# A graph layer with residual and norm: new head order of the loads, norms of a quarter in six tiles, a split last tile

## The chip, the cores and the metric

The kernel runs on one core of one Trainium2 chip. The metric is the device time of one execution in microseconds (us). The program is in Bass: each engine has an instruction list of its own, and semaphores order the lists against each other. TensorE is PE in the profile, VectorE is DVE, ScalarE is ACT, GpSimd is POOL and SyncE is SP.

## The reference

```python
mask = adj > 0
head = mask / max(sqrt(sum(mask * mask, axis=-1)), 1e-12)
inc = adj + head                       # 4096 x 4096, fp32
edge = (inc @ x) / sum(inc, axis=-1)   # x is 4096 x 256, fp32
z = x + edge
out = (z - mean(z)) / sqrt(var(z) + 1e-5)      # per row
```

Every row of adj needs the count of its positive entries before `inc` is known, and the matrix product has to keep fp32 accuracy. The adjacency matrix is 67 MB, x is 4 MB.

## The kernel before

The 4096 rows of adj are worked in 32 tiles of 128 rows. A tile lies in SBUF as 128 partitions by four quarters of 1024 columns (`raw`), in two slots `s`, even and odd tiles. x is loaded once in four pieces (`load_x(0)` to `load_x(3)`; chunks 0-7, 8-15, 16-23, 24-29) and two chunks of their own (`x_native`).

For each quarter q of a tile t the chain is:

1. SP loads the quarter with four DMAs (`load_quarter`, L154). From tile 2 on it first waits until VectorE has read the quarter of tile t-2 in the slot.
2. ACT `sign_quarter` (L235) sums the signs of a quarter.
3. PE sums the four partition groups with a small matmul: `sum_quadrants` (L1070) for the whole tile at once, or `sum_early` (L1049) for one quarter at once.
4. VectorE turns sums to counts: `count_of` (L659) or, by the quarter, `count_early` (L653).
5. POOL takes the power -0.5: `norm_of` (L496) for a tile, `norm_early` (L535) by the quarter. `norm_of` also does the power of the variance of the tile five before it (in tile t the one of tile t-4 in the same slot), for the final norm. `rstd_of` (L500) does a variance alone.
6. ACT `scale_quarter` (L246) writes raw times norm to PSUM, VectorE `inc_quarter` (L671) adds the mask-weighted part and `transpose_quarter` (L687) transposes 32x32 blocks to `incT`.
7. From tile 2 on `incT` is split in two fp32r parts: the high one by ACT (`round_quarter`, L257, quarters 0, 2, 3) or POOL (L530, quarter 1), the low one by POOL (`low_quarter`, L516).

The PE then does a tile's products: two chunks unsplit (L1075), 30 with the high part (L1124, 512 columns) and 30 with the low part (L1133, 256 columns). Tiles 0 and 1 are done unsplit (`unsplit_chunks`, L1075, four passes in fp32), so that the PE can start before x is split. Before them stand warm-up matmuls (L1080) whose result nothing uses.

After a tile's products VectorE computes y (`y_first` L719, `y_second` L724), the statistics (L729, L734, L738) and `shift_of` (L747); ACT `normalise` (L266) writes the result and SP stores it. `native_products(t)` waits for the y of tile t-2, whose PSUM bank it reuses.

The order on each engine is written out by hand for tiles 0 to 9; tiles 10 to 27 come from a loop over pairs, and the last tiles are written out again. `EARLY = 4` is the number of tiles whose norm is taken by the quarter. An engine takes its list strictly in that order, so a wait of one instruction holds all behind it.

## Time and profile before

| | us |
|---|---|
| median of 3 runs | 413.46 (413.26 to 413.9) |
| the profiled execution | 412.91 |
| span of its profile | 411.1 |
| PE busy in the span | 390.0 (95%) |
| ACT busy in the span | 373.6 (91%) |
| VectorE busy in the span | 361.5 (88%) |
| POOL busy in the span | 343.7 (84%) |
| HBM read and written | 75.50 MB and 4.19 MB |

The span runs from the first instruction to the last event of the trace; 1.8 us of the execution lie outside it. Busy times of one engine are shares of the whole span. Four engines over 80% busy means that the sum over the span does not tell which one sets the pace: stretches of the run have to be read one by one.

### The profile page before, as it was taken

What the parts mean: (1) busy time and instruction counts of PE and PEld (TensorE: products, weight loads), DVE (VectorE), ACT (ScalarE), POOL (GpSimd) and SP (SyncE); (2) the same over time, 40 slices, a digit from 0 to 9 for tenths busy, and PEclk for the clock granted to TensorE, in tenths of its full rate; (3) what the DMA queues carried; (4) which work ended last, traced back from release to release, by engine and by line L of the source; (5) the groups of instructions that cost most, each with busy time, mean ns of one, the idle gap of its engine ahead of it and who ended that gap; (6) DMA issues with size and microseconds to landing.
All of it is one profiled execution on the core that took longest, in us unless ns stands there. A gap on an engine that the chain in (4) does not pass through costs nothing.

```text
span 411.1 us, 8801 instructions
## 1 busy us (share of the span) xinstructions
PE 390.0 (95%) x2216; PEld 342.5 (83%) x2216; DVE 361.5 (88%) x750; ACT 373.6 (91%) x512; POOL 343.7 (84%) x214
## 2 busy tenths in 40 slices
PE   0789999999999999999999999999999999999994
PEld 0778888788888888888888888888888888888884
DVE  0799798999999999999999999999999999999922
ACT  4975999999999999999999999999999999998421
POOL 2210589898999999999999999999999999999960
PEclk9999999999999999999999999999999999999999
DMA  8999996776767766677666666777676666670010
GB/s 232 259 235 257 269 266 171 219 219 183 229 193 209 212 204 192 211 215 217 195 211 202 197 205 192 205 214 219 197 213 197 198 209 185 208 211 26 26 53 26
DMA packets 36178, 79.94 MB, mean 194 GB/s; under 512 B 9536, under 2 KB 17728, under 8 KB 36160
## 3 DMA queue, kind: packets, MB, share of 16 engines
q1 hardware_dynamic: 35776, 78.68, 66.7%
q10 hardware_dynamic: 384, 1.05, 0.9%
q8 instruction: 8, 0.13, 0.1%
q14 instruction: 10, 0.08, 0.1%
HBM read 75.50 MB, written 4.19 MB: 194 GB/s over the span
## 4 chain that ended last, share of the span: by engine, by line
PE 53%; ACT 6%; issue 5%; DVE 4%; POOL 1%; DMA 1%; SPq 0%; POOLq 0%; ACTq 0%; DVEq 0%
PE edge L1124 32%; PE edge L1133 17%; PE edge L1075 4%; ACT scaled L246 2%; DVE inc L671 2%; ACT inc_split L257 2%; ACT sign_out L235 2%; DVE incT L687 1%; POOL inc_split L516 1%; PE sums L1070 1%; DMA raw<-in_adj_dram 1%; ACT rows L266 0%; SPq L154 0%; POOL small L500 0%; DVE rows L719 0%
## 5 line engine op out<-in xcount | busy, mean ns | idle before, releaser
L516 POOL TENSOR_TENSOR inc_split<-incT,inc_split 128x960 fp32r<-128x960 f32 x120 | 269.2, 2267 | 5.3 <-ACT inc_split L257 2.1
L1124 PE MATMUL edge<-x_split,inc_split 128*128 128x512 f32 (+1 forms) x930 | 222.4, 392 | 0.9 <-ACT inc_split L257 0.9
L1124 PEld LDWEIGHTS edge<-x_split,inc_split 128*128 128x128 f32 x930 | 168.0, 188 | 34.7 <-ACT inc_split L257 2.7
L671 DVE SCALAR_TENSOR_TENSOR inc<-raw,scaled 128x1024 f32<-128x1024 f32 x128 | 154.5, 1208 | 4.9 <-ACT scaled L246 4.4
L687 DVE STREAM_TRANSPOSE incT<-inc 128x1024 f32<-128x1024 f32 x128 | 156.3, 1230 | 0.7
L246 ACT ACTIVATE scaled<-raw,small 128x1024 f32<-128x1024 f32 x128 | 141.2, 1106 | 4.8 <-POOL small L535 3.3
L235 ACT ACTIVATE sign_out<-raw 128x1024 int8<-128x1024 f32 x128 | 133.6, 1045 | 1.3 <-DMA raw<-in_adj_dram 1.3
L1133 PEld LDWEIGHTS edge<-x_split,inc_split 128*128 128x128 f32 x900 | 112.0, 191 | 2.4
L1133 PE MATMUL edge<-x_split,inc_split 128*128 128x256 f32 x900 | 113.1, 283 | 0.0
L257 ACT CAST inc_split<-incT 128x960 fp32r<-128x960 f32 x90 | 86.2, 983 | 0.3 <-DVE incT L687 0.2
L535 POOL TENSOR_TENSOR small<-small 128x1 f32<-128x1 f32 x16 | 8.8, 552 | 38.6 <-DVE small L653 38.6
L496 POOL TENSOR_TENSOR small<-small 128x5 f32<-128x5 f32 x28 | 32.9, 1176 | 8.4 <-DVE small L659 7.9
L266 ACT ACTIVATE rows<-rows,small 128x256 f32<-128x256 f32 x32 | 19.2, 601 | 20.6 <-DVE small L747 20.6
L1075 PE MATMUL edge<-x_native,incT 128*128 128x256 f32 x128 | 33.6, 383 | 1.9 <-DVE incT L687 1.1
L530 POOL TENSOR_SCALAR inc_split<-incT 128x960 fp32r<-128x960 f32 x30 | 30.1, 1003 | 0.8 <-PE edge L1124 0.8
L1075 PE MATMUL edge<-x_stage,incT 128*128 128x256 f32 x120 | 28.3, 386 | 0.0
L1075 PEld LDWEIGHTS edge<-x_native,incT 128*128 128x128 f32 x128 | 21.9, 190 | 4.4 <-DVE incT L687 2.7
L719 DVE SCALAR_TENSOR_TENSOR rows<-edge,small,rows 128x256 f32<-128x256 f32 x30 | 14.3, 478 | 12.6 <-PE edge L1133 10.5
L1075 PEld LDWEIGHTS edge<-x_stage,incT 128*128 128x128 f32 x120 | 22.0, 190 | 3.2 <-DMA x_stage<-in_x_dram 0.6
L235 ACT ACTIVATION_READ_ACCUMULATOR sign_out<-raw 128x1 f32 x128 | 24.1, 188 | 0.0
L1049 PEld LDWEIGHTS sums<-small,quad_sum 128*128 128x128 f32 x28 | 5.5, 221 | 12.8 <-issue 7.1
L1049 PE MATMUL sums<-small,quad_sum 128*128 128x1 f32 x28 | 5.1, 252 | 11.7 <-ACT sign_out L235 11.7
(37 smaller groups left out, 136.3 us busy)
## 6 DMA issues: line engine op xcount, KB each, us to landing
raw<-in_adj_dram SPq DMA_DIRECT2D x504, 128.0 KB, 2.6
rows<-in_x_dram SPq DMA_DIRECT2D x32, 128.0 KB, 2.1
out_dram<-rows SPq DMA_DIRECT2D x32, 128.0 KB, 1.7
x_stage<-in_x_dram SPq DMA_DIRECT2D x12, 256.0 KB, 10.4
raw<-in_adj_dram ACTq DMA_DIRECT2D x8, 128.0 KB, 5.2
x_stage<-in_x_dram SPq DMA_DIRECT2D x4, 192.0 KB, 14.6
x_native<-in_x_dram SPq DMA_DIRECT2D x4, 64.0 KB, 5.9
```

The lines of the kernel that those rows point to most:

```text
L235: nc.scalar.activation(sign_out[:, q % 2, :], raw[:, s, q, :], ACT.Sign, scale=SIGN_SCALE, bias=SIGN_BIAS, accum_out=part_sums[:, s, 1, q: ...
L246: nc.scalar.mul(scaled[q % 2][:, :], raw[:, s, q, :], norm[:, s, q:q + 1]).then_inc(scaled_ready, 1)
L257: nc.scalar.copy(hi_of(s, q), incT[:, s, 0:SPLIT, q, :]).then_inc(hi_by_act, 1)
L266: nc.scalar.activation(y[:, s, :], y[:, s, :], ACT.Identity, scale=norm_rstd[:, s, G:G + 1], bias=shift[:, s:s + 1]).then_inc(result_ready, 1)
L496: nc.gpsimd.tensor_tensor(norm_rstd[:, s, :], count_var[:, s, :], powers[:, :], ALU.pow).then_inc(norm_ready, 1)
L516: nc.gpsimd.tensor_tensor(lo_of(s, q), incT[:, s, 0:SPLIT, q, :], hi_of(s, q).bitcast(fp32), ALU.subtract).then_inc(lo_by_pool, 1)
L530: nc.gpsimd.tensor_scalar(hi_of(s, q), incT[:, s, 0:SPLIT, q, :], 1.0, 1.0, ALU.mult, ALU.mult).then_inc(hi_by_pool, 1)
L671: nc.vector.scalar_tensor_tensor(inc[:, q, :], raw[:, s, q, :], 0.0, scaled[q % 2][:, :], ALU.is_gt, ALU.add, accum_out=part_sums[:, s, 0, ...
L687: nc.vector.transpose(incT[:, s, :, q, :].rearrange("p (b l) j -> p b l j", l=2), inc[:, q, :].rearrange("p (b j l) -> p b l j", j=SQ, l=2 ...
L1075: return nc.tensor.matmul(edge[s][:, 0:D], incT[:, s, b, :, :].rearrange("p q j -> p (q j)"), x_of_b, start=start, stop=stop)
L1124: last = nc.tensor.matmul(edge[s][:, c0:c1], inc_split[s][:, 0, b, :, :].rearrange("p q j -> p (q j)"), x_split[:, b, :, :].rearrange("p h ...
L1133: last = nc.tensor.matmul(edge[s][:, D:2 * D], inc_split[s][:, 1, b, :, :].rearrange("p q j -> p (q j)"), x_split[:, b, 0, :], start=False ...
```

## The change

It does the following.

- SP issues two quarters of raw tile 2 ahead of x's pieces 2 and 3, the other two behind them.
- `EARLY` goes from 4 to 6: tiles 4 and 5 get their norms by the quarter. The final norm's power for tiles 0 and 1 is a `rstd_of` of its own.
- VectorE normalises tiles 0 to 3 itself (one `tensor_scalar` on 128x256); `shift_of` and ACT's `normalise` start at tile 4.
- The last tile's low products go to the other PSUM bank. `y_last` takes the high part while they run, and adds the low part after. VectorE normalises the last tile (`normalise_last`), and its store waits on a semaphore of its own. `rstd_of(28)`, `rstd_of(29)` and `shift_of(29)`, `shift_of(30)` stand earlier.
- Four of 21 warm-up matmuls are gone, and the others are spread anew.
- The orders of tiles 0 to 13 on ACT, POOL, VectorE and PE are written anew; the loop starts at tile 14. PE takes 10 chunks of tile 1 before x's piece 2 is needed.

```diff
-    EARLY = 4
+    EARLY = 6
@@ SP
             load_x(0)
             load_x(1)
+            load_quarter(2, 0, 0, True)
+            load_quarter(2, 0, 1, True)
             load_x(2)
             load_x(3)
-            for k in range(G):
-                load_quarter(2, 0, k, True)
+            load_quarter(2, 0, 2, True)
+            load_quarter(2, 0, 3, True)
...
-            for t in range(TILES - 2, TILES):
-                store(t, t % 2)
+            store(TILES - 2, 0)
+            sp.wait_ge(last_ready, 1)
+            sp.dma_start(out_rows[TILES - 1], y[:, 1, :]).then_inc(stored[1], 16)
@@ ACT (start; the rest of tiles 0 to 13 is ordered anew too)
             def normalise(t, s):
-                act.wait_ge(shift_ready, t + 1)
+                act.wait_ge(shift_ready, t - 3)
...
             sign_early(0, 0)
+            sign_early(0, 1)
             scale_early(0, 0)
-            sign_early(0, 1)
+            scale_early(0, 1)
             sign_early(0, 2)
             sign_early(0, 3)
-            scale_early(0, 1)
             scale_early(0, 2)
+            sign_early(1, 0)
             scale_early(0, 3)
-            sign_early(1, 0)
...
-            scale_quarter(4, 0, 0)
-            scale_quarter(4, 0, 1)
-            normalise(0, 0)
+            scale_early(4, 1)
...
-            normalise(31, 1)
@@ POOL
             norm_early(3, 2)
+            low_quarter(2, 0, 3, reuse=False)
             norm_early(3, 3)
-            low_quarter(2, 0, 3, reuse=False)
+            round_quarter(3, 1, 1, staged=True)
+            rstd_of(0, 0)
             low_quarter(3, 1, 0)
-            round_quarter(3, 1, 1, staged=True)
-            norm_of(4, 0)
+            norm_early(4, 0)
             low_quarter(3, 1, 1)
+            norm_early(4, 1)
+            norm_early(4, 2)
             low_quarter(3, 1, 2)
+            norm_early(4, 3)
             low_quarter(3, 1, 3)
             round_quarter(4, 0, 1)
-            norm_of(5, 1)
+            norm_early(5, 0)
+            norm_early(5, 1)
+            rstd_of(1, 1)
             low_quarter(4, 0, 0)
+            norm_early(5, 2)
             low_quarter(4, 0, 1)
             low_quarter(4, 0, 2)
+            norm_early(5, 3)
             low_quarter(4, 0, 3)
@@ VectorE
+            def normalise_by_dve(t, s):
+                if t < EARLY - 4:
+                    dve.wait_ge(rstd_ready, t + 1)
+                else:
+                    dve.wait_ge(norm_ready, t + 5 - EARLY)
+                nc.vector.tensor_scalar(y[:, s, :], y[:, s, :], mean_var[:, s, 0:1], norm_rstd[:, s, G:G + 1],
+                                        ALU.subtract, ALU.mult).then_inc(result_ready, 1)
+
+            def y_last(t, s, u):
+                dve.wait_ge(hi_used, t - FIRST_SPLIT + 1)
+                dve.wait_ge(xres_in[s], 16 * (u + 1))
+                dve.wait_ge(stored[s], 16 * u)
+                after(t, 2)
+                step(nc.vector.scalar_tensor_tensor(y[:, s, :], edge[s][:, D:2 * D], rdeg[:, :], xres,
+                                                    ALU.mult, ALU.add))
+                after(t, 3)
+                nc.vector.scalar_tensor_tensor(y[:, s, :], edge[s][:, 0:D], rdeg[:, :], y[:, s, :],
+                                               ALU.mult, ALU.add).then_inc(last_part, 1)
+                dve.wait_ge(edge_ready, t + 1)
+                dve.wait_ge(last_part, 1)
+                nc.vector.scalar_tensor_tensor(y[:, s, :], edge[1 - s][:, 0:D], rdeg[:, :], y[:, s, :],
+                                               ALU.mult, ALU.add).then_inc(y_ready, 1)
+
+            def normalise_last(t, s, u):
+                dve.wait_ge(rstd_ready, 6)
+                dve.wait_ge(stored[s], 16 * u)
+                nc.vector.tensor_scalar(y[:, s, :], y[:, s, :], mean_var[:, s, 0:1], norm_rstd[:, s, G:G + 1],
+                                        ALU.subtract, ALU.mult).then_inc(last_ready, 1)
...
             statistics(2, 0)
-            shift_of(1, 1)
+            inc_quarter(5, 1, 0)
             mean_variance(2, 0)
-            inc_quarter(5, 1, 0)
+            normalise_by_dve(1, 1)
...
-            shift_of(28, 0, alone=1)
+            shift_of(28, 0, alone=3)
+            shift_of(29, 1, alone=4)
...
-            shift_of(29, 1, alone=2)
+            shift_of(30, 0, alone=5)
             degree(31, 1)
             inverse_degree(31, 1)
-            y_first(31, 1, 15)
-            y_second(31, 1)
+            y_last(31, 1, 15)
             statistics(31, 1)
             mean_variance(31, 1)
             variance_eps(31, 1)
-            shift_of(30, 0, alone=3)
-            shift_of(31, 1, alone=4)
+            normalise_last(31, 1, 15)
@@ PE
                 pe.wait_ge(lo_by_pool, G * t_split + G)
+                lo_out = edge[s][:, D:2 * D]
+                if last_tile:
+
+                    pe.wait_ge(y_ready, t)
+                    lo_out = edge[1 - s][:, 0:D]
...
-            unsplit_chunks(0, 0, 0, 18, {4: lambda: sum_early(1, 3)})
-            unsplit_chunks(1, 1, 0, 2)
-            unsplit_chunks(0, 0, 18, B)
+            unsplit_chunks(0, 0, 0, 16, {1: lambda: sum_early(1, 3)})
             sum_degree(0, 0)
...
+            unsplit_chunks(1, 1, 0, 10, {4: lambda: sum_early(2, 0)})
+            unsplit_chunks(0, 0, 16, 18)
+            sum_early(2, 1)
+            unsplit_chunks(1, 1, 10, 11)
+            unsplit_chunks(0, 0, 18, 31)
+            unsplit_chunks(1, 1, 11, 12)
+            unsplit_chunks(0, 0, 31, B)
...
+            tile(2, 0, {("native", 1): lambda: sum_early(3, 2), ("hi", 10): lambda: sum_early(3, 3),
+                        ("lo", 3): lambda: sum_early(4, 0), ("lo", 16): lambda: sum_early(4, 1),
+                        ("lo", 27): lambda: sum_early(4, 2)}, first=True)
+            tile(3, 1, {("native", 0): lambda: sum_degree(2, 0), ("hi", 0): lambda: sum_early(4, 3),
+                        ("hi", 15): lambda: sum_early(5, 0), ("hi", 20): lambda: sum_early(5, 1),
+                        ("hi", 26): lambda: sum_early(5, 2), ("lo", 4): lambda: sum_degree(3, 1)})
```

## Rows read from the trace of the kernel before

**Rows 1.** Busy time by stretch: start:end, length, busy (count) by engine, PEclk, DMA.

```profile
24.02:54.27 30.25, 30.25 (x147) 26.02 (x147) 27.28 (x37) 23.82 (x30) 8.96 (x10) 1.00 1.05 258
54.27:78.77 24.50, 23.72 (x141) 21.00 (x140) 21.92 (x47) 24.45 (x35) 20.91 (x14) 1.00 0.82 222
78.77:162.81 84.04, 82.84 (x470) 71.17 (x471) 80.27 (x173) 84.04 (x118) 80.67 (x45) 1.00 0.69 204
162.81:393.72 230.91, 230.91 (x1343) 204.62 (x1341) 215.97 (x458) 223.02 (x307) 222.72 (x121) 1.00 0.63 187
```

**Rows 2.** Timeline of ScalarE in the loop: start, length, engine, line, operation.

```profile
241.41 0.60 ACT L266 ACTIVATE rows<-rows,small 128x256 f32<-128x256 f32 x1
241.92 1.88 ACT L257 CAST inc_split<-incT 128x960 fp32r<-128x960 f32 x2
243.70 1.11 ACT L246 ACTIVATE scaled<-raw,small 128x1024 f32<-128x1024 f32 x1
244.75 1.04 ACT L235 ACTIVATE sign_out<-raw 128x1024 int8<-128x1024 f32 x1
```

**Rows 3.** Timeline of TensorE where tiles 4, 10 and 11 begin, with waits.

```profile
78.77 1.10 PE L1075 MATMUL edge<-x_native,incT 128*128 128x256 f32 x4 [0.78 <-DVE rows L724]
151.47 3.03 PE L1124 MATMUL edge<-x_split,inc_split 128*128 128x256 f32 x13 [0.70 <-ACT inc_split L257]
162.81 1.03 PE L1075 MATMUL edge<-x_native,incT 128*128 128x256 f32 x4
```

**Rows 4.** ScalarE's last rounding of tile 11, from its timeline.

```profile
161.07 1.88 ACT L257 CAST inc_split<-incT 128x960 fp32r<-128x960 f32 x2
```

**Rows 5.** Timeline of the start: VectorE, weight load, ScalarE.

```profile
13.91 1.22 DVE L671 SCALAR_TENSOR_TENSOR inc<-raw,scaled 128x1024 f32<-128x1024 f32 x1 [0.20 <-ACT scaled L246]
24.02 0.73 PEld L1075 LDWEIGHTS edge<-x_native,incT 128*128 128x128 f32 x4 [1.31 <-DVE incT L687]
31.13 1.25 DVE L687 STREAM_TRANSPOSE incT<-inc 128x1024 f32<-128x1024 f32 x1
33.20 1.90 ACT L262 CAST x_split<-x_stage 128x2048 fp32r<-128x2048 f32 x1 [2.05 <-DMA x_stage<-in_x_dram]
54.02 0.98 ACT L257 CAST inc_split<-incT 128x960 fp32r<-128x960 f32 x1
```

**Rows 6.** TensorE, timeline: chunks of tile 1, two records each, sums between.

```profile
44.31 2.40 PE L1075 MATMUL edge<-x_stage,incT 128*128 128x256 f32 x10
46.69 4.13 PE L1075 MATMUL edge<-x_stage,incT 128*128 128x256 f32 x18
50.80 2.40 PE L1075 MATMUL edge<-x_stage,incT 128*128 128x256 f32 x10
```

**Rows 7.** Warm-up matmuls, timeline, early and later.

```profile
13.38 4.19 PE L1080 MATMUL edge<-quad_sum 128*128 128x128 f32 x18
18.77 1.36 PE L1080 MATMUL edge<-quad_sum 128*128 128x128 f32 x10
```

**Rows 8.** Groups by line: busy, mean ns, idle before and releasers.

```profile
L535 POOL TENSOR_TENSOR small<-small 128x1 f32<-128x1 f32 x16 | 8.8, 552 | 38.6 <-DVE small L653 38.6
L496 POOL TENSOR_TENSOR small<-small 128x5 f32<-128x5 f32 x28 | 32.9, 1176 | 8.4 <-DVE small L659 7.9 <-ACT inc_split L257 0.4
L246 ACT ACTIVATE scaled<-raw,small 128x1024 f32<-128x1024 f32 x128 | 141.2, 1106 | 4.8 <-POOL small L535 3.3 <-DVE inc L671 1.3 <-POOL small L496 0.2
L659 DVE TENSOR_SCALAR small<-sums 128x4 f32<-128x4 f32 x28 | 4.5, 159 | 11.4 <-PE sums L1070 11.4
```

**Rows 9.** Timeline of the end, after the last product.

```profile
405.46 0.48 DVE L719 SCALAR_TENSOR_TENSOR rows<-edge,small,rows 128x256 f32<-128x256 f32 x1 [7.42 <-PE edge L1133]
405.98 0.48 DVE L724 SCALAR_TENSOR_TENSOR rows<-edge,small,rows 128x256 f32<-128x256 f32 x1
408.06 0.21 DVE L747 TENSOR_SCALAR small<-small 128x1 f32<-128x1 f32 x1 [0.54 <-POOL small L500]
408.31 0.60 ACT L266 ACTIVATE rows<-rows,small 128x256 f32<-128x256 f32 x1 [0.15 <-DVE small L747]
```

More of the change, by code:

```diff
@@ new lines, in _ @@
+            inc_quarter(10, 0, 2)
+            y_first(8, 0, 4)
+            count_of(11, 1)
+            y_second(8, 0)
+            inc_quarter(10, 0, 3)
+            transpose_quarter(10, 0, 2)
+            shift_of(7, 1)
+            statistics(8, 0)
+            transpose_quarter(10, 0, 3)
+            mean_variance(8, 0)
+            inc_quarter(11, 1, 0)
+            variance_eps(8, 0)
+            transpose_quarter(11, 1, 0)
+            degree(9, 1)
+            inc_quarter(11, 1, 1)
+            transpose_quarter(11, 1, 1)
@@ new lines, in _ @@
+            inc_quarter(11, 1, 2)
+            inverse_degree(9, 1)
+            count_of(12, 0)
+            transpose_quarter(11, 1, 2)
+            inc_quarter(11, 1, 3)
+            shift_of(8, 0)
+            y_first(9, 1, 4)
+            transpose_quarter(11, 1, 3)
+            y_second(9, 1)
+            inc_quarter(12, 0, 0)
+            statistics(9, 1)
+            transpose_quarter(12, 0, 0)
+            mean_variance(9, 1)
+            inc_quarter(12, 0, 1)
+            variance_eps(9, 1)
@@ new lines, in _ @@
+            inc_quarter(12, 0, 2)
+            degree(10, 0)
+            transpose_quarter(12, 0, 1)
+            inverse_degree(10, 0)
+            count_of(13, 1)
+            y_first(10, 0, 5)
+            transpose_quarter(12, 0, 2)
+            y_second(10, 0)
+            inc_quarter(12, 0, 3)
+            shift_of(9, 1)
+            statistics(10, 0)
+            transpose_quarter(12, 0, 3)
+            inc_quarter(13, 1, 0)
+            mean_variance(10, 0)
+            inc_quarter(13, 1, 1)
@@ L919, in _ @@
+            variance_eps(11, 1)
+            with dve.Fori(7, PAIRS - 2) as u:
                 inc_quarter(2 * u, 0, 0)
@@ L1152, in _ @@
             warm_up()
+            sum_early(1, 0)
             warm_up()
@@ L1194, in _ @@
                 t = TILES - 2 + s
-                tile(t, s, {SUMS_AT: lambda: sum_quadrants(t, s, signs=False)})
+                tile(t, s, {SUMS_AT: lambda: sum_quadrants(t, s, signs=False)}, last_tile=(s == 1))
 _INS = ["x", "adj"]
```

356 lines of the change are left out of this document (224 added, 132 removed).

## The prediction

> **What bounds the kernel now.** I read the busy times by stretch first [rows 1]. From 162.81 to 393.72 TensorE is busy for all of 230.91 us. That is 20 tiles, so a tile costs 11.54 us there, and nothing shortens it in this change. From 54.27 to 162.81 nine tiles take 108.54 us; nine times 11.54 is 103.9. So 4.7 us are lost between tile 2 and tile 11, and the reader is to see in the same rows who loses them: ScalarE is busy 84.04 of 84.04 us in 78.77 to 162.81, while TensorE is at 82.84, VectorE at 80.27 and GpSimd at 80.67.
>
> Then I read the timeline of ScalarE for one tile [rows 2]. Starts lie 0.51 us behind a normalise, 1.78 behind two roundings (0.89 each), 1.05 behind a scale; a sign takes 1.04. A tile is 4 signs, 4 scales, 3 roundings and a normalise: 4.16 + 4.20 + 2.67 + 0.51 = 11.54 us. ScalarE needs as much for a tile as TensorE, so it never catches up by itself: a lag at tile 3 lasts until something is taken from its list. TensorE's waits show the lag [rows 3]: tile 10's high products stand 0.70 us behind ScalarE's rounding, tile 4 stands 0.78 us behind y of tile 2. From tile 11 on the rounding is ready in time: it starts the last two at 161.07 and ends at 162.95 [rows 4], and the high products begin some 0.9 us behind 162.81 [rows 3]. So in the loop ScalarE is about 0.7 us ahead.
>
> Last the start and the end. Tile 0's products begin at 24.02 behind a transpose of VectorE, tile 1's last transpose ends at 32.38, x's piece 2 lands at 33.20 [rows 5]. After the last product there are two y steps, the statistics, a power, a shift and a normalise in series [rows 9].
>
> **The start.** SP's order puts 1 MB of raw tile 2 ahead of x's last two pieces. The queue moves 258 GB/s in this stretch [rows 1], so 1.05 MB is 4.1 us: piece 2 lands near 37.3 and not 33.2. Tile 2's quarters 2 and 3 land as before, since the bytes up to there are the same. What covers the late x: before piece 2 TensorE now has 16 + 10 + 2 + 1 = 29 chunks. A chunk is found from [rows 6]: 44.31 to 46.69 is five chunks and a sum, 46.69 to 50.80 nine and a sum; so four are 1.73 us, one is 0.43 and a sum is 0.22. The first 16 fit ahead of tile 1's last transpose. Tile 1 should be ready earlier than 32.38: the sign of quarter 1 now stands ahead of the scale of quarter 0, so VectorE's second inc, which waited for ScalarE at 13.91 [rows 5], comes about a microsecond earlier, and count_early(1,1), which held a transpose, stands later. I take 1.4 us (bounds 0 and 2): tile 1 ready at 31.0, and tile 0 near 22.7. Thirteen chunks and two sums behind it end at 37.0, about when piece 2 lands. In all 48 chunks and 7 sums follow: 31.0 + 20.8 + 1.5 + 0.2 for the x pieces = 53.5 for tile 2's start, against 54.27.
>
> But tile 2's high products also need ScalarE's last rounding, which began at 54.02 [rows 5]. ScalarE takes the signs of quarters 0 and 1 in the gaps where it waits for x, yet quarter 3 lands no earlier, and its list from there is as long as before. Placing its instructions one by one at the durations of [rows 2] gives the rounding's end at 54.75 and not 55.0. So of 0.8 us TensorE keeps 0.4.
>
> **Tiles 2 to 13.** Four normalises leave ScalarE: 4 x 0.51 = 2.04 us. With the 0.25 from the start and the 0.7 that it is ahead in the loop, ScalarE would allow TensorE to be 3.0 us earlier at tile 13. TensorE's own account: it loses 4.7 now. Of the new time it must spend the early sums: two that it had, (3,2) and (3,3), and eight new ones, 10 x 0.22 = 2.2 us at most. So 2.5 remain, plus 0.4 from the start: 2.9 us. The two limits lie side by side, and 2.9 is the cap.
>
> GpSimd gets eight norms by the quarter at 0.55 us [rows 8] and two powers of a variance, less two whole norms (1.18 each [rows 8]): 3.1 us more. It was idle 3.6 us in 54.27 to 78.77 and 3.4 us in 78.77 to 162.81 [rows 1]. Its round of tile 3's quarter 1 now stands ahead of a low part for which it waited. By its list it ends tile 3's low parts near 73.0 and tile 4's near 85.8, each about a microsecond ahead of TensorE. Its cost is nothing while this cover holds. VectorE gets eight counts less two (0.16 each) and four 128x256 normalises (0.33 each, below) in place of four shifts: some 2 us in all. It was idle 6.4 us in the two stretches [rows 1]; 2.9 go to the earlier end and 2.0 to the new work, which leaves 1.5. That is thin.
>
> What I take off the cap: each new quarter norm is a loop of sign, sum on TensorE at a fixed place among its products, count on VectorE, power on GpSimd and scale. In the 16 that exist ScalarE waited 3.3 us for the power [rows 8], 0.2 for each. Eight more would be 1.6 by that; 0 if the orders hide them. Most of the 3.3 lies in tile 0, where ScalarE had little else to do, so I take half: 0.8. That leaves 2.1 us (bounds: 2.9, and 1.3 with all 1.6; VectorE short, see below, takes more).
>
> **The end.** The two y steps of the high part run beside the last 30 low products, which take 3.6 us; one step stays behind them. 405.46 to 405.98 is a step [rows 9]: 0.52 us saved. Behind the power the shift starts at 408.06 and the normalise ends at 408.91 [rows 9], 0.85 us. Now one tensor_scalar of 128x256 on VectorE is there. The trace has none; its price lies between 0.21 for the same operation on one column and 0.48 for a step of 256 columns with three inputs [rows 9]. I take 0.33: it has 256 columns but fewer inputs. 0.52 us saved. The store behind it is as long as before. Together 1.04 (bounds 0.9 and 1.2).
>
> The Trainium skill (VectorE: DVE Perf Modes, the perf-mode tier table) says that an fp32 tensor_scalar in SBUF takes two elements a cycle; by the fixed term and clock in that page's section The TRN2 errata this would be an estimate of 0.29 us, and the sum would be 0.04 better at the end.
>
> **The sum.** 2.1 + 1.05 = 3.15 us. The profiled execution took 412.91 for a span of 411.1; it would take 409.8. It lies 0.55 below the median of the runs, and the difference carries over: 413.46 - 3.15 = 410.3 us.
>
> **The rivals.**
>
> A. Only the end pays. The quarter norms hold ScalarE by 0.2 us and more each, in tiles 4 and 5 where nothing gives it back, and the other re-ordering loses 0.5: the middle gains nothing to 0.5. For it: ScalarE has no idle time at all now, so each new wait counts in full. Against it: it is 2 us ahead by the normalises. Time: 413.46 - 1.05 - 0.2 = 412.2.
>
> B. VectorE becomes the bound. It waits 11.4 us for sums before its 28 whole counts, 0.4 each [rows 8]. If it meets that at each of tiles 6 to 13 it needs 3.3 us where 1.5 are left, so 1.8 of the 2.9 are gone, and with half of the 0.8 for ScalarE's waits the middle gives 0.7: 413.46 - 1.05 - 0.7 = 411.7. Against it: between 78.77 and 162.81 it has only 3.8 idle now for all waits.
>
> C. TensorE's first products run slowly. The first 18 warm-up records took 4.19 us, 0.23 each; later ten took 1.36, 0.14 each [rows 7], though the granted clock reads 1.00 in both. Four warm-ups fewer, and gaps between them, may leave tile 0 in the slow state. For at most a stretch such as the 4.19 us it would lose half, 2.1 us, of which the wait for tile 1 (30.0 to 31.0) hides 1.0: 1.1 us, 411.4. The Trainium skill (TensorE: Matmul & The Clock Gate, Part 1) states that the array is throttled by default and that activity releases it, a rule that speaks against taking warm-ups away. Against it: 17 of 21 stay, and sums stand between them.
>
> D. The loads don't do what they should: signs of tile 2 taken early only move ScalarE's waits, and tile 2 starts no earlier. 0.4 less: 410.7.
>
> E. Slower. The mechanism is the same loop of the quarter norm, at its dear price. TensorE's list holds sum_early at fixed places in tiles 2 and 3; if the sign is not ready, TensorE itself stands, and if TensorE is late, ScalarE stands at the scale. ScalarE lost 4.8 us before scales in all [rows 8], nearly all at quarter norms. Were eight loops to cost 0.6 each on both engines in turn, 4.8 us, plus the 0.5 that re-ordering may lose, this is 5.3 against gains of 3.95 (2.9 and 1.05): 414.8. It turns slower from 0.5 us for each loop on.
>
> **How the numbers follow.** Forecast 0.50, with its own range 409.3 to 411.4; A 0.15; B 0.12; C 0.05; D 0.08; E 0.10. The range of all: at the low end the cap of 2.9 and 1.2 at the end, 409.3, and 0.3 for what the start may give, 409.0; at the high end A with 0.7 more of waits, 412.9. E lies outside. A change within 0.2% (0.83 us) can't be told from none: faster means under 412.63. Forecast, B, C and D are faster, 0.75, and 0.05 of A, which ends 0.4 from that bound: 0.80. The other 0.10 of A and 0.01 of E lie within 0.83 us of before, 0.11, and E leaves 0.09 slower.
>
> **What would show it.** Right: tile 2's first product near 53.5 and its high products near 54.8; no wait for x's piece 2 over 0.3 us; in tiles 3 to 13 TensorE's waits for ScalarE's rounding below 1 us in sum; tile 14's products 2 to 3 us earlier than the same tile before (162.81 + 3 x 11.54 = 197.4); ScalarE's idle time before scales in tiles 4 and 5 under 1 us; from the last product to the last VectorE instruction 2.4 us instead of 3.5. Wrong: idle time of ScalarE before L246 from GpSimd of over 2 us behind 60 (A, E), VectorE without idle time and TensorE waiting for its transposes (B), chunks of tile 0 at 0.8 us (C), or a tensor_scalar over 0.5 us.

## The result and the profile after

The changed kernel takes 412.02 us (median of 20 runs) against 413.82 us for the kernel before (20 runs beside it). The ratio is 0.9961 with a 95% interval of 0.9949 to 0.9972, about 1.6 us less (the medians differ by 1.8). A second set of runs gave 0.9947 [0.9926, 0.9968], 2.2 us less. The forecast was 3.15 us less, 410.3 us: the direction was right, the size 1.4 to 2 times what came, and 412.02 lies above the forecast's own range of 409.3 to 411.4. The profiled execution took 410.89 us with a span of 409.1; the spans differ by 2.0 us.

Busy time of the changed kernel by stretch, in the columns of [rows 1] (the engines stand in the order TensorE, its weight load, VectorE, ScalarE, GpSimd). The stretches end where tiles 2, 10, 15 and 31 begin on TensorE (16 lies in the warm-ups; tile 0 begins at 22.31):

```profile
16.00:53.63 37.63, 35.12 (x178) 30.22 (x178) 32.85 (x49) 30.68 (x39) 10.74 (x13) 1.00 1.05 257
53.63:148.25 94.62, 94.62 (x557) 84.38 (x557) 91.97 (x195) 93.32 (x130) 92.31 (x59) 1.00 0.72 210
148.25:207.87 59.62, 58.84 (x338) 50.80 (x336) 55.96 (x121) 59.62 (x83) 56.47 (x32) 1.00 0.68 203
207.87:392.66 184.79, 184.79 (x1075) 163.42 (x1074) 172.49 (x367) 177.37 (x244) 178.38 (x98) 1.00 0.60 183
392.66:409.10 16.44, 11.70 (x69) 10.21 (x67) 5.04 (x18) 0.60 (x1) 4.07 (x4) 1.00 0.10 32
```

The reader is to see where TensorE is busy for a whole stretch (94.62 of 94.62 and 184.79 of 184.79), and where, between tile 2 and tile 31, it is not: only from tile 10 to 15. There ScalarE has no idle time at all, 59.62 of 59.62, as it had ahead of tile 11 in [rows 1]. The saturated stretch has moved, it has not gone. The same boundaries read from the timelines of four executions:

| stretch (a tile alone is 11.545) | before | after | before again | after again |
|---|---|---|---|---|
| to tile 2's first product | 54.27 | 53.63 | 54.41 | 54.44 |
| tiles 2 to 9 | 95.48 | 94.62 | 96.31 | 94.60 |
| tiles 10 to 14 | 59.24 | 59.62 | 59.85 | 60.07 |
| tiles 15 to 30 | 184.73 | 184.79 | 184.79 | 184.77 |
| tile 31 to the end of the span | 17.38 | 16.44 | 17.34 | 16.42 |

Eight tiles at 11.545 are 92.36, five are 57.73. So tiles 2 to 9 cost 2.26 over that, which is the price of the ten early sums; every stall there is gone. Tiles 10 to 14 lost 1.5 to 2.1 us before and lose 1.9 to 2.3 after. That row is where the missing gain is. One execution of the kernel before differs from the other by 1.5 us between tiles 2 and 31 (339.45 and 340.95), so the middle's gain is known only as 0.4 to 1.5 us.

TensorE in the changed kernel where tile 10 begins (the tile sum is L1253), in the columns of [rows 3]:

```profile
148.25 1.03 PE L1258 MATMUL edge<-x_native,incT 128*128 128x256 f32 x4
149.42 3.70 PE L1307 MATMUL edge<-x_split,inc_split 128*128 128x256 f32 x16
153.65 0.36 PE L1253 MATMUL sums<-small,quad_sum 128*128 128x8 f32 x2 [0.53 <-issue]
153.86 1.40 PE L1307 MATMUL edge<-x_split,inc_split 128*128 128x512 f32 x5
```

The high products begin 0.2 late, where [rows 3] had 0.70 before. But in the middle of them TensorE now stands 0.53 us at the sum. That one matmul sums tile 10's rows and the signs of tile 12, so it waits for ScalarE's last sign of tile 12. ScalarE's timeline of the same time (a sign is L240, a scale L251):

```profile
142.97 1.04 ACT L240 ACTIVATE sign_out<-raw 128x1024 int8<-128x1024 f32 x1
144.91 1.06 ACT L240 ACTIVATE sign_out<-raw 128x1024 int8<-128x1024 f32 x1 [0.81 <-DMA raw<-in_adj_dram]
152.41 1.05 ACT L240 ACTIVATE sign_out<-raw 128x1024 int8<-128x1024 f32 x1
```

The last of these signs ends at 153.46, its sum comes at 153.65. At 144.91 ScalarE had waited 0.81 for quarter 1 of raw tile 12. VectorE frees that quarter of the slot with its inc of tile 10's quarter 1, and SP issues the load behind it:

```profile
138.40 1.18 DVE L751 SCALAR_TENSOR_TENSOR inc<-raw,scaled 128x1024 f32<-128x1024 f32 x1
139.76 6.09 SPq L156 DMA_DIRECT2D raw<-in_adj_dram  x9
```

The inc ends at 139.58, and the load lands 5.3 us later. (The 2.9 us in the expectation of e_swap below are counted from the next inc, at 140.85, which frees quarter 2.) ScalarE, now two microseconds ahead, meets a loop through VectorE and the load. In the kernel before it has no such wait in the first execution, and in the second three, 1.1 us in sum; so the wait is no property of the new kernel alone.

Groups by line of the changed kernel, in the columns of [rows 8]:

```profile
L583 POOL TENSOR_TENSOR small<-small 128x1 f32<-128x1 f32 x24 | 13.2, 554 | 37.2 <-DVE small L733 37.0
L544 POOL TENSOR_TENSOR small<-small 128x5 f32<-128x5 f32 x26 | 30.7, 1179 | 9.4 <-DVE small L739 9.0 <-ACT inc_split L262 0.4
L251 ACT ACTIVATE scaled<-raw,small 128x1024 f32<-128x1024 f32 x128 | 141.1, 1107 | 2.8 <-DVE inc L751 1.2 <-POOL small L583 1.2 <-POOL small L544 0.2
L240 ACT ACTIVATE sign_out<-raw 128x1024 int8<-128x1024 f32 x128 | 133.7, 1045 | 4.5 <-DMA raw<-in_adj_dram 4.3
```

There are 24 quarter powers in place of 16, and ScalarE waits 1.2 us for them in place of 3.3. Eight more loops of the quarter norm cost it no added wait for the power.

The start and the end of the changed kernel, timeline in the columns of [rows 5] and [rows 9]:

```profile
30.07 1.06 ACT L240 ACTIVATE sign_out<-raw 128x1024 int8<-128x1024 f32 x1 [2.47 <-DMA raw<-in_adj_dram]
36.41 1.90 ACT L267 CAST x_split<-x_stage 128x2048 fp32r<-128x2048 f32 x1 [2.35 <-DMA x_stage<-in_x_dram]
404.40 0.48 DVE L842 SCALAR_TENSOR_TENSOR rows<-edge,small,rows 128x256 f32<-128x256 f32 x1 [2.58 <-PE edge L1321]
405.89 0.55 POOL L548 TENSOR_TENSOR small<-small 128x1 f32<-128x1 f32 x1 [9.71 <-DVE small L818]
406.48 0.41 DVE L848 TENSOR_SCALAR rows<-rows,small 128x256 f32<-128x256 f32 x1 [0.67 <-POOL small L548]
406.92 0.34 SPq L222 DMA_DIRECT2D out_dram<-rows  x1
```

x's piece 2 lands at 36.4 (37.3 was forecast). At the end one y step stands behind the last product in place of two, and one normalise of 0.41 us behind the power in place of the shift and ScalarE's instruction.

### The profile page after: what moved, and what is told of

Read it like the earlier page. It is cut to its first block, busy times and chain, and to the rows that moved or that the text cites. A ratio compares the mean times of both kernels' runs of the same rounds, so it can differ in the third digit from the quotient of the medians.

```text
span 409.1 us, 8775 instructions
## 1 busy us (share of the span) xinstructions
PE 389.3 (95%) x2224; PEld 343.1 (84%) x2224; DVE 364.2 (89%) x757; ACT 371.4 (91%) x507; POOL 346.3 (85%) x222
## 3 DMA queue, kind: packets, MB, share of 16 engines
q10 hardware_dynamic: 384, 1.05, 0.8%
## 4 chain that ended last, share of the span: by engine, by line
PE 83%; POOL 4%; issue 4%; SPq 4%; DMA 3%; DVE 1%; ACT 1%; POOLq 0%; ACTq 0%
PE edge L1307 46%; PE edge L1321 23%; PE edge L1258 12%; POOL inc_split L564 3%; DMA x_stage<-in_x_dram 3%; SPq L156 3%; PE sums L1253 1%; SPq L179 1%; DVE incT L767 1%; POOL inc_split L578 0%; PE sums L1232 0%; SPq L184 0%; POOL small L548 0%; DVE inc L751 0%; ACT scaled L251 0%
## 5 line engine op out<-in xcount | busy, mean ns | idle before, releaser
L251 ACT ACTIVATE scaled<-raw,small 128x1024 f32<-128x1024 f32 x128 | 141.1, 1107 | 2.8 <-DVE inc L751 1.2
L240 ACT ACTIVATE sign_out<-raw 128x1024 int8<-128x1024 f32 x128 | 133.7, 1045 | 4.5 <-DMA raw<-in_adj_dram 4.3
L583 POOL TENSOR_TENSOR small<-small 128x1 f32<-128x1 f32 x24 | 13.2, 554 | 37.2 <-DVE small L733 37.0
L544 POOL TENSOR_TENSOR small<-small 128x5 f32<-128x5 f32 x26 | 30.7, 1179 | 9.4 <-DVE small L739 9.0
L271 ACT ACTIVATE rows<-rows,small 128x256 f32<-128x256 f32 x27 | 16.2, 599 | 10.5 <-DVE small L857 10.5
L240 ACT ACTIVATION_READ_ACCUMULATOR sign_out<-raw 128x1 f32 x128 | 24.1, 188 | 0.0
L1232 PEld LDWEIGHTS sums<-small,quad_sum 128*128 128x128 f32 x44 | 8.4, 213 | 10.4 <-issue 7.1
L1232 PE MATMUL sums<-small,quad_sum 128*128 128x1 f32 x44 | 7.4, 236 | 9.3 <-ACT sign_out L240 9.3
```

The source lines that it names most:

```text
L240: nc.scalar.activation(sign_out[:, q % 2, :], raw[:, s, q, :], ACT.Sign, scale=SIGN_SCALE, bias=SIGN_BIAS, accum_out=part_sums[:, s, 1, q: ...
L251: nc.scalar.mul(scaled[q % 2][:, :], raw[:, s, q, :], norm[:, s, q:q + 1]).then_inc(scaled_ready, 1)
L271: nc.scalar.activation(y[:, s, :], y[:, s, :], ACT.Identity, scale=norm_rstd[:, s, G:G + 1], bias=shift[:, s:s + 1]).then_inc(result_ready, 1)
L544: nc.gpsimd.tensor_tensor(norm_rstd[:, s, :], count_var[:, s, :], powers[:, :], ALU.pow).then_inc(norm_ready, 1)
```

## The experiments

Behind each expectation stand the median time, its ratio to the kernel before (run beside it) and the 95% interval of the ratio. Two theories stood after the comparison. **Sum**: TensorE loses at the tile sum, since it waits there for a sign that ScalarE gives late after the wait for a refilled slot. **Work**: ScalarE simply has too much to do until tile 15, and its last rounding comes late.

**The end by itself (e_end).** The kernel before, with the new `y_last`, `normalise_last` the low products in the other bank, `shift_of(30)` earlier and a semaphore of its own for the last store, and nothing else.

```diff
-            y_first(31, 1, 15)
-            y_second(31, 1)
+            y_last(31, 1, 15)
...
-            shift_of(31, 1, alone=4)
+            normalise_last(31, 1, 15)
```

> The kernel before with the new end alone (y_last, normalise_last, the last low products in the other bank, shift_of(30) earlier). By the prediction's term: 1.05 us less than before (0.9 to 1.2), and the stretch from the last product to VectorE's last instruction 2.5 us. Rival: the waits of the last tile (for y of tile 30, for the high part) hold TensorE, gain under 0.5 us.

Measured 413.48 us, ratio 0.9986 [0.9971, 1.0]: 0.6 us with an interval that reaches none. The span is blurred by the start (tile 2 at 55.14), the tail is not: from tile 31 to the end 16.46 us against 17.38 and 17.34. That is 0.9 us less in every execution with this end, where 1.05 was forecast (bounds 0.9 and 1.2). Its last instruction in the timeline:

```profile
408.96 0.41 DVE L762 TENSOR_SCALAR rows<-rows,small 128x256 f32<-128x256 f32 x1 [0.66 <-POOL small L502]
```

**The sign one place later (e_swap).** In ScalarE's list `scale_quarter(11, 1, 0)` goes ahead of the sign that waited.

```diff
-            sign_quarter(12, 0, 6, 1)
             scale_quarter(11, 1, 0)
+            sign_quarter(12, 0, 6, 1)
```

> The changed kernel with one swap on ScalarE: scale_quarter(11, 1, 0) stands ahead of sign_quarter(12, 0, 6, 1). Theory R (refill): in the changed kernel ScalarE waited 0.81 us for the load of that quarter, whose slot VectorE had freed only 2.9 us before, and tile 10's high products stood behind its rounding; with the scale first 0.3 to 0.8 us of the wait go, T11 starts 0.3 to 0.8 us earlier and the time falls by 0.2 to 0.8 us. Rival S (ScalarE's work as such is the bound): the wait reappears at the next sign, no change (within 0.2 us).

412.1 us, 0.9953 [0.9936, 0.9971]. Tile 10 takes 12.06 us and not 12.72, but tile 14 takes 12.13 and not 11.72: tiles 10 to 14 are 59.46. The wait for the load is gone, and the 0.2 to 0.8 us that theory R gave the time didn't come: the loss reappears further on, as rival S has it.

**The sums later in TensorE's list (e_sums).**

```diff
-            tile(10, 0, {("hi", 15): lambda: sum_quadrants(10, 0)})
-            tile(11, 1, {("hi", 15): lambda: sum_quadrants(11, 1)})
-            tile(12, 0, {("hi", 14): lambda: sum_quadrants(12, 0)})
-            tile(13, 1, {("hi", 12): lambda: sum_quadrants(13, 1)})
-            SUMS_AT = ("hi", 12)
+            tile(10, 0, {("hi", 19): lambda: sum_quadrants(10, 0)})
+            tile(11, 1, {("hi", 18): lambda: sum_quadrants(11, 1)})
+            tile(12, 0, {("hi", 17): lambda: sum_quadrants(12, 0)})
+            tile(13, 1, {("hi", 15): lambda: sum_quadrants(13, 1)})
+            SUMS_AT = ("hi", 14)
```

> The changed kernel with the tile sum on TensorE later among the high products: tiles 10 to 13 at chunk 19, 18, 17, 15 (was 15, 15, 14, 12) and in the loop at 14 (was 12). Theory R2: TensorE itself stands at the small sum until ScalarE's last sign of the tile two on is there (0.5 to 0.9 us in tile 10, some in 13 and in the loop), so the later place gives back 0.6 to 1.3 us. Rival S: ScalarE's roundings are late by as much, TensorE stands at the high products instead, no change. Second rival: the later count holds GpSimd and ScalarE's scales, slower by 0.2 to 1 us.

411.82 us, 0.9961 [0.9931, 0.9992]. Tiles 10 and 11 take 11.55 each, tile 12 12.42, tile 13 11.54, tile 14 11.79: 58.85, with 0.34 lost in tile 8. The stretch is 0.8 us shorter; a gain in the time can't be told from the intervals.

**Both (e_both).**

> Both edits, the swap and the later sums. R and R2 together: 0.8 to 1.8 us less than the changed kernel, near 410.3 us, what the prediction had. S: no change.

411.82 us, 0.9953 [0.9935, 0.9971]; the profiled execution took 410.25 with a span of 408.5. Tile 10 is 11.54, and the loss is at tile 12's high products, behind ScalarE's rounding:

```profile
172.72 1.66 PE L1307 MATMUL edge<-x_split,inc_split 128*128 128x256 f32 x7 [0.46 <-ACT inc_split L262]
```

Tiles 10 to 14 are 59.09. The wait at tile 10's sum is what the theory says it is, and with it gone 0.5 of 1.9 us come back. The 0.8 us or more that was expected in the time didn't come. "Sum" alone is not the cause.

**Half the bytes (e_light).** Loads of raw from tile 4 on bring only half the columns, so the rows from tile 4 on are computed on old columns in part.

```diff
-            eng.dma_start(raw[SQ * g:SQ * (g + 1), s, k, :], adj_v[t, g, :, k, :]).then_inc(raw_in[s][k], 16)
+            c = COLS if isinstance(t, int) and t < 4 else COLS // 2
+            eng.dma_start(raw[SQ * g:SQ * (g + 1), s, k, 0:c], adj_v[t, g, :, k, 0:c]).then_inc(raw_in[s][k], 16)
```

> The changed kernel, but from tile 4 on each load brings only the first half of the columns of its quarter (half the bytes; the rest of the quarter keeps the values of an earlier tile, so the output is not the reference's). All instructions and waits stay. Theory R (refill): ScalarE's gaps between 54 and 186 us (2.4 us in the changed kernel, 0.6 in the kernel before) are waits of a sign for the slot's load; they shrink below 1 us, its rounding of tile 14 ends 0.8 to 1.5 us earlier, and the time falls by 0.6 to 1.5 us. Rival S (ScalarE's own work): no change in the gaps and within 0.3 us in the time.

411.79 us, 0.994 [0.9922, 0.9957]. The stretch from tile 10 on (148 to 210 us):

```profile
148.00:210.00 62.00, 61.53 (x358) 53.62 (x357) 58.66 (x127) 61.65 (x85) 59.33 (x33) 1.00 0.42 113
```

The load moves 113 GB/s and no sign waits for it from 54 us on. Tile 10 falls to 11.83, but tiles 12, 13 and 14 take 11.72, 11.88 and 12.10: 59.08 in all. So waits for loads account for some 0.5 us, and 1.35 us are lost without one. In tile 14 TensorE stands at the sum for a sign of ScalarE, which itself waited for no load:

```profile
200.90 0.38 PE L1254 MATMUL sums<-small,quad_sum 128*128 128x8 f32 x2 [0.32 <-ACT sign_out L241]
```

The expectation gives ScalarE gaps of 2.4 us from 54 to 186 us in the changed kernel and 0.6 in the kernel before. The traces have 1.3 and 0.05 there, and 0.3 here.

**Normalises left out (e_nonorm).** ScalarE doesn't normalise tiles 4 to 10, so those output rows are left unnormalised; 3.6 us less for it. Their stores wait for VectorE's shift instead, which also frees SP's queue earlier.

```diff
-            normalise(4, 0)
...
-            normalise(10, 0)
...
-            shift_of(4, 0)
+            shift_of(4, 0, done=result_ready)
```

> The changed kernel without the final normalise of tiles 4 to 10 (left out: these rows are stored before scaling and shifting; 7 x 0.51 = 3.6 us of ScalarE's work). Rival S: ScalarE's work sets the pace, its rounding of tile 14 ends up to 3.6 us earlier, TensorE has no waits from tile 4 to 14, time 1.0 to 1.7 us less (TensorE's own account is the next bound). Theory R: the freed time turns into waits for the loads, gaps of ScalarE grow from 2.4 to 5 us or more, and the time falls by less than 0.5 us.

411.01 us, 0.9914 [0.9899, 0.9928]. Tiles 11 to 14 are 11.54 to 11.55 each, as TensorE alone; tile 10 still takes 12.54. ScalarE and TensorE in the timeline:

```profile
146.77 1.06 ACT L240 ACTIVATE sign_out<-raw 128x1024 int8<-128x1024 f32 x1 [1.10 <-DMA raw<-in_adj_dram]
155.01 0.36 PE L1246 MATMUL sums<-small,quad_sum 128*128 128x8 f32 x2 [0.52 <-issue]
```

"Work" holds for tiles 12 to 14 and "Sum" for tile 10. The wait at the slot, 0.81 us in the changed kernel, is 1.10 here, and ScalarE is idle for 2.7 us from 54 to 186 us where it was 1.3. Tiles 2 to 30 take 0.84 us less (338.19 against 339.03). Neither expectation fits: TensorE still stands in tile 10, and the gaps stay under 5 us.

**Both re-orderings and no normalises (e_add).** The edits of the last two groups together (the same rows left unnormalised).

> The changed kernel with both re-orderings of e_both (tile sums of tiles 10 to 13 later in TensorE's list, the scale of tile 11's quarter 0 ahead of the second sign of tile 12), and with ScalarE's normalises of tiles 4 to 10 left out, so that those rows of the output are not normalised. Theory: tiles 10 to 15 lose 1.9 us over six tiles of 11.545 in two shares of their own, one where TensorE stands at the tile sum for ScalarE's late sign (about 1.0, which e_both took out of tile 10) and one where ScalarE has too much work to give the rounding in time (about 1.1, which e_nonorm took out of tiles 12 to 15). Then both go: every tile from 4 on costs 11.54 to 11.6, tile 10 to tile 15 is 57.8 us (59.6 in the changed kernel), tile 2 to tile 31 about 337.2, and the time is 1.8 below the changed kernel, near 410.2. Rival 1: the shares are one loss seen at two places; then T10 to T15 stays at 58.7 as with e_nonorm, tile 2 to 31 at 338.2, and the time is as there. Rival 2: a third share, of VectorE or GpSimd, is next in line; then tiles 10 to 15 show waits for the low part or the transposes and T10 to T15 is 58.3 to 59.

410.54 us, 0.9925 [0.9909, 0.9941]. Tile 10 takes 11.54, tile 12 12.45, tile 14 11.77: 58.85, and 57.8 was expected if the shares add. They don't. VectorE, SP's queue, ScalarE and TensorE in the timeline of this kernel:

```profile
158.05 1.21 DVE L744 SCALAR_TENSOR_TENSOR inc<-raw,scaled 128x1024 f32<-128x1024 f32 x1
158.87 0.36 SPq L171 DMA_DIRECT2D rows<-in_x_dram  x1
159.87 6.38 SPq L156 DMA_DIRECT2D raw<-in_adj_dram  x11
164.86 1.06 ACT L240 ACTIVATE sign_out<-raw 128x1024 int8<-128x1024 f32 x1 [1.58 <-DMA raw<-in_adj_dram]
171.86 0.98 ACT L262 CAST inc_split<-incT 128x960 fp32r<-128x960 f32 x1
172.89 4.15 PE L1300 MATMUL edge<-x_split,inc_split 128*128 128x256 f32 x18 [0.65 <-ACT inc_split L262]
```

VectorE's inc of tile 12's first quarter ends at 159.26 and frees the slot; SP issues the load behind the row of x, from 159.87 on. ScalarE asks for it (tile 14's first sign) at 163.28, waits 1.58 us, and every instruction behind that in its list is late, tile 12's last rounding at 171.86 included, for which TensorE stands until 172.89. ScalarE is short of a load here and not of time. Rival 1, one loss seen at several places, put 58.7, and 58.85 came (338.25 from tile 2 to 31 where it put 338.2); rival 2, whose range of 58.3 to 59 holds it too, would have shown waits for the low part or the transposes.

**More normalises on VectorE (e_dve8).** Both re-orderings, and VectorE normalises tiles 4 to 7 too.

```diff
-            normalise(4, 0)
...
-            shift_of(4, 0)
+            normalise_by_dve(4, 0)
```

> The changed kernel with both re-orderings of e_both and with VectorE normalising tiles 4 to 7 as well (the output is whole). It takes 4 x 0.51 = 2.0 us more off ScalarE and gives VectorE four normalises of 0.5 to 1.1 us in place of four shifts. Theory that ScalarE's work is what is left in tiles 10 to 15: T10 to T15 falls to 58 to 58.5, tile 2 to tile 31 from 338.5 (e_both) to 337.5, and the time is 0.5 to 1.0 below e_both, if VectorE has the 2 to 3 us free. Rival: VectorE, 364 of 409 us busy, has no room beside GpSimd; its transposes come late in tiles 6 to 10, TensorE waits for VectorE's roundings' input there, and tile 2 to tile 10 grows from 94.6 by 0.5 to 2 us; the time is the same as e_both or up to 1 us above.

412.81 us, 0.9974 [0.9958, 0.9991]: the rival won. The waits of this kernel between 90 and 160 us (line, what it waited for: sum, times, longest):

```profile
POOL small L540 <- DVE small L735: 3.7, 5, 1.3
ACT inc_split L262 <- DVE incT L763: 3.6, 4, 1.3
```

and its stretch of tiles 7 to 10:

```profile
115.13:162.54 47.41, 47.17 (x270) 40.94 (x269) 46.95 (x95) 45.12 (x62) 44.12 (x25) 1.00 0.68 203
```

VectorE is busy 46.95 of 47.41 us, and ScalarE waits for its transposes. Tiles 7 to 10 take 11.81, 11.95, 11.85 and 11.80. With four more normalises VectorE is the bound.

**The four normalises back on ScalarE (e_normact).**

```diff
+            normalise(0, 0)
...
-            normalise_by_dve(0, 0)
+            shift_of(0, 0, alone=1)
```

> The changed kernel with the normalises of tiles 0 to 3 given back to ScalarE (2.04 us more on its list), placed as in the kernel before. Rival S: the time rises by 1.5 to 2.0 us, gaps of ScalarE stay at 2.4. Theory R: 1 us or more of it fills gaps in which ScalarE waited for loads, the gaps shrink to 1 us or so, and the time rises by 0.3 to 1.0 us.

418.33 us, 1.0085 [1.0053, 1.0117], 6 us slower and far more than 4 x 0.51; neither theory put it there. Nearly all of the excess has one place, its ScalarE timeline:

```profile
102.52 1.06 ACT L240 ACTIVATE sign_out<-raw 128x1024 int8<-128x1024 f32 x1 [3.35 <-DMA raw<-in_adj_dram]
```

and the waits of SP's queue between 85 and 110 us:

```profile
SPq L175 <- ACT rows L271: 6.0, 2, 3.7
```

SP's list has the store of a tile ahead of the next loads. The store waited for ScalarE's result up to 3.7 us, and the loads behind it with it. Tile 6 took 16.95 us. Where VectorE normalises early, it also releases SP's queue early; this was no part of the forecast.

**Tile 2's loads behind x again (e_order),** the orders of all engines left new.

```diff
-            load_quarter(2, 0, 0, True)
-            load_quarter(2, 0, 1, True)
             load_x(2)
             load_x(3)
+            load_quarter(2, 0, 0, True)
+            load_quarter(2, 0, 1, True)
```

> The changed kernel with the loads in the old order: all of raw tile 2 behind x's pieces. By the prediction the signs of tile 2's quarters 0 and 1 then come some 8 us later, behind x, and TensorE, whose sum_early(2,0) and sum_early(2,1) stand among the first products of tile 1, waits for them: tile 2 starts 3 to 5 us later and the time rises by 2 to 4 us. Rival D of the prediction (the loads' order does nothing by itself): within 0.5 us.

422.2 us, 1.0184 [1.0161, 1.0208], 10 us slower with tile 2 at 64.01, where 2 to 4 us were expected. ScalarE's timeline:

```profile
38.85 1.06 ACT L240 ACTIVATE sign_out<-raw 128x1024 int8<-128x1024 f32 x1 [10.93 <-DMA raw<-in_adj_dram]
```

The new list has that sign ahead of x's split. The order of the loads and the order of the lists are one edit; the loads' share can't be measured with the lists left as they are.

**Both kernels again (look_before, look_after),** for the spread of single stretches.

> The kernel before, unchanged, looked at on the chip on which the next three run. The theory that the head (to tile 2's first product) is set by how fast the loads land on that chip: tile 2 starts at 54.3 to 55.6, as far from the changed kernel as on the first chip (0.4 to 0.9 us later than it), while tile 2 to tile 31 take 339.5 within 0.5 us. Rival: tile 2 starts at 54.3 on any chip and the changed kernel's later starts of 55.2 in the second group of runs came from its own edits.

> The changed kernel, unchanged, on the same chip. Tile 2 to tile 31 take 339.0 within 0.4 us, with the lost time again in tiles 10 to 14 and ScalarE's gaps at 2 to 2.5 us; its start is 0.4 to 0.9 us ahead of the kernel before here too. If the head gains nothing here, the 0.6 us read at the start were a difference of loads between two executions.

414.53 and 412.14 us, the table's last two columns. Tile 2's start is the same in this pair, 54.41 and 54.44. In all executions with the new start it is 53.26 to 55.28, with the old one 54.27 to 55.14 (e_order aside). Tiles 2 to 30 took 339.44 in the changed kernel, 339.0 within 0.4 having been expected, and 340.95 in the kernel before, where 339.5 within 0.5 was.

**Another form of VectorE's normalise (e_stt).**

```diff
-                nc.vector.tensor_scalar(y[:, s, :], y[:, s, :], mean_var[:, s, 0:1], norm_rstd[:, s, G:G + 1],
-                                        ALU.subtract, ALU.mult).then_inc(result_ready, 1)
+                nc.vector.scalar_tensor_tensor(y[:, s, :], y[:, s, :], mean_var[:, s, 0:1],
+                                               norm_rstd[:, s, G:G + 1].to_broadcast([P, D]),
+                                               ALU.subtract, ALU.mult).then_inc(result_ready, 1)
```

> The changed kernel with VectorE's normalise of tiles 0 to 3 as a scalar_tensor_tensor (second tensor a broadcast column) in place of a tensor_scalar, which took 0.52 to 1.17 us beside GpSimd's work and 0.41 us alone at the end, against 0.33 in the prediction. Theory P (it is the form with one tensor that meets GpSimd at SBUF): 0.5 us each, 1.3 us of VectorE's time back, slots free earlier, 0 to 0.5 us less in the time. Rival (any form with all tensors in SBUF meets GpSimd): 0.8 us or more each, no change in the time.

410.92 us, 0.9924 [0.99, 0.9948]. The instruction is slower, not faster (below), so theory P is wrong and the rival right, and tiles 2 to 30 take 339.29 as in the changed kernel (339.03 and 339.44). The lower time goes with an early tile 2, 53.26; the interval overlaps that of the changed kernel on the same chip, 0.9926 to 0.9968, and I claim no gain.

**The three edits and a rounding moved up (e_best),** `scale_quarter(13, 1, 1)` behind `round_quarter(12, 0, 3)`.

> The swap and the later sums, the form of the line above, and round_quarter(12, 0, 3) ahead of scale_quarter(13, 1, 1) on ScalarE, since tile 12's high products stood 0.46 us behind that rounding with the first two edits. If the order is what is left, tile 12 takes 11.6 to 11.8 us instead of 12.28, tile 2 to tile 31 take 337.6 to 338.2 (338.5 with the two edits, 339.0 in the changed kernel), time 0.8 to 1.3 us below the changed kernel. If ScalarE's work as a whole is what is left, the wait moves to tile 13 or 14 and the stretch stays at 338.5.

411.81 us, 0.9941 [0.9919, 0.9963]. Tiles 12 to 14 take 12.34, 12.23 and 12.27: the move loses in tiles 12 to 14 more than e_both had gained. That is the expectation's other case, in which the wait only moves. No version with a whole output is shown to be faster than the changed kernel; e_nonorm and e_add, which leave rows unnormalised, are at 0.9914 and 0.9925.

## Why the forecast had the direction and missed the size

**The cap on the middle is the step that failed.** "It loses 4.7 now. Of the new time it must spend the early sums [...] So 2.5 remain" counts every stall from tile 2 to 11 as removable. Of the 4.7 (4.64), 3.1 lay in tiles 2 to 9, and nothing but the sums is left of it. The 1.5 of tile 10 [rows 3] did not go: five tiles from 10 on lose 1.9 after. Tile 31 starts 1.06 us earlier (1.48 in the second pair) where 2.1 was forecast.

**The reason given for it failed too.** "ScalarE would allow TensorE to be 3.0 us earlier at tile 13" adds 2.04 of relief, 0.25 from the start and 0.7 of slack. The 0.7 isn't there. ScalarE's last two roundings of tile 14, in the changed kernel and in e_both:

```profile
194.62 1.87 ACT L262 CAST inc_split<-incT 128x960 fp32r<-128x960 f32 x2
194.42 1.87 ACT L262 CAST inc_split<-incT 128x960 fp32r<-128x960 f32 x2
```

They end at 196.49 and 196.29, and tile 15 begins at 207.87 and 207.23, 11.38 and 10.94 us behind. In all eleven executions that have the loop's tile sum at chunk 12, before and after the change, this distance is 11.37 to 11.42 us; in the five that have it at chunk 14 it is 10.92 to 10.96. Two chunks are 0.46 us (sixteen high products took 3.70). So TensorE's place in the loop hangs on ScalarE's by the tile sum, which awaits a sign of the tile two further on, in the kernel before as much as after. It also says what e_both's 0.5 us are: the later place of the sum. Its ScalarE gained only 0.1 us. [rows 3] showed only the waits before native and high products. A row of the same timeline of the kernel before, 3 us further on, showed the coupling, and I didn't take it up:

```profile
154.79 0.38 PE L1070 MATMUL sums<-small,quad_sum 128*128 128x8 f32 x2 [0.28 <-ACT sign_out L235]
```

The relief didn't arrive whole either. From tile 2's start to the end of that rounding, in the kernel before and after:

```profile
54.27:197.57 143.30, 141.32 (x812) 123.00 (x811) 135.15 (x289) 143.25 (x201) 135.07 (x76) 1.00 0.71 207
53.63:196.49 142.86, 142.07 (x826) 125.31 (x827) 137.21 (x295) 141.56 (x197) 137.79 (x84) 1.00 0.70 207
```

| execution | length | ScalarE busy | ScalarE idle |
|---|---|---|---|
| before | 143.30 | 143.25 | 0.05 |
| after | 142.86 | 141.56 | 1.30 |
| before again | 144.76 | 143.34 | 1.42 |
| after again | 143.29 | 141.71 | 1.58 |
| e_light | 142.31 | 141.64 | 0.67 |
| e_nonorm | 141.93 | 138.83 | 3.10 |
| e_both | 142.76 | 141.69 | 1.07 |
| e_add | 142.53 | 138.73 | 3.80 |

Busy time falls by 1.6 to 1.7 us where 2.04 was taken. In the first pair 1.25 us more are idle, 0.81 of it the one wait for a slot; in the second pair only 0.16, since the kernel before waited for loads there too. With 3.6 us more taken, e_nonorm is idle 1.8 us longer than the changed kernel and e_add 2.7 longer than e_both, for waits on slots, on VectorE's transposes and on its shift. So the more ScalarE is relieved, the more of it turns into waits; for the four normalises of this change alone the share differs between the two pairs. Against the kernel before, ScalarE's last rounding is 0.84 us earlier at tile 2, 1.9 to 2.1 at tiles 9 to 11 and 1.1 from tile 12 on. The step down at tile 12 is the list's: the new one has five scales between the last roundings of tiles 11 and 12, the old one four.

**The 0.8 us for eight new quarter norms wasn't there.** ScalarE waits less for them than before. By the cap alone the forecast would have been 2.9 for head and middle, and the miss larger: this error hid part of the other.

**Right:** the sums (2.2 forecast, 2.26 measured); the stalls of tiles 2 to 9; GpSimd as no bound; the end in its bounds, 1.05 forecast and 0.93 measured, of which 0.08 is the normalise (0.41, not 0.33). The estimate of 0.29 us that the prediction worked out from the Trainium skill (VectorE: DVE Perf Modes, the perf-mode tier table) is further off, and the measurement decides. **Not to be told:** the start. Tile 0 is at 22.31 (22.7 forecast) and tile 1 at 31.04 (31.0), but tile 2's start scatters by 2 us, more than the 0.4 forecast. The loads scatter with it: ScalarE's split of x's piece 2 starts at 35.63 in the execution with tile 2 at 53.26 (e_stt) and at 38.55 in one with 55.21 (e_nonorm).

**The rivals.** A said that only the end pays and the middle gives nothing to 0.5. Its 412.2 lies near what came, and the middle's 0.42 in the first pair fits it; the 1.51 of the second doesn't. Its mechanism is false: ScalarE waits less for the quarter norms than before. B is not this kernel (VectorE 55.96 of 59.62 while ScalarE is full), but it is the next wall: e_dve8. C is false: 16 records of unsplit products take 3.72 us at 23.93 and 3.70 us at 32.99. D isn't separated. E is false.

**What stays open.** Relief of ScalarE (e_nonorm), of the sums (e_both) and both (e_add) leave 1.0, 1.4 and 1.1 us in tiles 10 to 14. Of the 2.04 us taken from ScalarE, 0.3 to 0.4 us don't show in its busy time, which I didn't follow. That e_add's tile 12 stands behind a slot's load was read from its rows; what holds its tile 14 for 0.2 us was not followed. Whether another order of ScalarE's signs and SP's loads removes the rest wasn't tried.

## What to carry to other kernels

An engine's relief is worth only as much as the next loop lets it use: before counting it, follow what the engine would ask for earlier (here the sign's slot, which comes 5.3 to 5.6 us after VectorE's read has freed it) and whether that can be earlier too. Look too for a fixed distance between the bound engine's tile and another engine's instruction: if it stays when the schedule changes, there is no slack between the two. A stall in the stretch where one schedule passes into another is not removable until a row shows what ends it; count the ones whose releaser the edit touches, and list every wait of the bound engine, the small sum in the middle included. A list order and the order of its loads are one edit, and a store in a shared queue passes a late result on to the loads behind it.
